# Layer 1 of a two-layer graph kernel: each tile of edges counted once over six nodes, and the counts applied to x in three bf16 parts

**Profile.** How to read it: one execution, slowest core, us unless ns; L and a number is a source line. 1 busy time by engine, 2 the same in 40 slices (tenths; PEclk the granted TensorE clock), 3 DMA queues, 4 the chain that set the end, 5 groups by cost and what they waited for, 6 DMA issues and landing times. The chain is left out here.

```text
span 3870.6 us, 70863 instructions
## 1 busy us (share of the span) xinstructions
PE 2700.1 (70%) x18822; PEld 2066.8 (53%) x18822; DVE 2496.4 (64%) x10750; ACT 1732.0 (45%) x4321; POOL 2447.1 (63%) x2407
## 2 busy tenths in 40 slices
PE   0799999999999999955545555555555555555553
PEld 0466666666666665544545445445555555454552
DVE  8455555555555553477777777767776777777667
ACT  0355555555555555434444444444444444444441
POOL 1665665566666660027777777777777777777773
PEclk6599999999999999777777777777767777767775
DMA  5111111111111110053333333333333333333332
GB/s 98 42 39 39 38 40 38 39 39 38 40 38 39 39 40 0 0 175 106 106 104 105 105 105 104 106 104 104 106 105 105 105 106 105 106 105 104 105 105 61
DMA packets 294706, 299.02 MB, mean 77 GB/s; under 512 B 190796, under 2 KB 228446, under 8 KB 294558
## 3 DMA queue, kind: packets, MB, share of 16 engines
q0 software_dynamic: 102144, 262.56, 23.5%
q1 hardware_dynamic: 190330, 35.62, 5.1%
q10 hardware_dynamic: 2212, 0.60, 0.1%
HBM read 279.17 MB, written 15.18 MB: 76 GB/s over the span
## 5 line engine op out<-in xcount | busy, mean ns | idle before, releaser
L1215 POOL DMA_INDIRECT got<-rows,idx x1624 | 1596.4, 983 | 759.3 <-issue 735.6
L673 POOL DMA_INDIRECT got<-in_x_dram,idx x756 | 827.7, 1095 | 529.8 <-DMA idx<-src_tab 312.0
L1341 PE MATMUL sum_ps<-whot,got 128*128 128x128 f32 x3262 | 608.8, 360 | 505.3 <-ACT whot L1323 505.3
L1341 PEld LDWEIGHTS sum_ps<-whot,got 128*128 128x128 f32 x3262 | 560.6, 266 | 536.7 <-ACT whot L1323 269.3
L1355 PE MATMUL er_ps<-win,hot_t 128*128 128x128 bf16 x4893 | 429.6, 263 | 463.6 <-ACT win L1305 349.0
L1355 PEld LDWEIGHTS er_ps<-win,hot_t 128*128 128x128 bf16 x4893 | 396.8, 122 | 493.5 <-issue 363.4
L864 PE MATMUL c_ps<-right,left 128*128 128x392 bf16 x1728 | 596.7, 345 | 25.9 <-DVE right L778 25.9
L1261 DVE TENSOR_TENSOR s_s<-got,er_ps 128x896 f32<-128x896 f32 x232 | 252.3, 1087 | 481.2 <-DMA got<-rows,idx 476.5
L1323 ACT ACTIVATE whot<-hot,w_s 128x128 f32<-128x128 bf16 x1624 | 499.3, 388 | 7.6
L778 DVE TENSOR_SCALAR right<-codes_f,coded 128x392 bf16<-128x392 f16 x1728 | 430.6, 319 | 0.0
L835 ACT COPY work<-c_ps 128x392 f32<-128x392 f32 x432 | 205.7, 483 | 477.2 <-PE kinds_ps L866 461.8
(11 more groups left out here) (228 smaller groups left out, 3280.5 us busy)
## 6 DMA issues: line engine op xcount, KB each, us to landing
got<-rows,idx POOLq DMA_INDIRECT x1624
got<-in_x_dram,idx POOLq DMA_INDIRECT x756
stage<-packed SPq DMA_DIRECT2D x432, 5.0 KB
win_in<-parts SPq DMA_DIRECT2D x59, 96.0 KB
idx<-src_tab SPq DMA_DIRECT2D x344, 3.5 KB, 2.5
parts<-split SPq DMA_DIRECT2D x13, 384.0 KB, 3.4
rows<-nodes SPq DMA_DIRECT2D x13, 256.0 KB, 3.4
rows<-work SPq DMA_DIRECT2D x13, 256.0 KB, 3.7
```

The lines of the kernel that those rows point to most:

```text
L673: pool.indirect_dma_start(got[:, c, i, :], None, x, bass.IndirectOffsetOnAxis(ap=idx[:, c, i:i + 1], axis=0)).then_inc(gathered[c], 16)
L1215: pool.indirect_dma_start(got[:, c, i, :], None, rows, bass.IndirectOffsetOnAxis(ap=idx[:, c, i:i + 1], axis=0)).then_inc(gathered[c], 16)
L1341: mm = pe.matmul(sum_ps[:, 0:P], got[:, c, i, D:2 * D], whot[:, c % 2, i, :], start=(c == 0 and i == 0), stop=(c == NC - 1 and i == CHUNK ...
```

**Starting point.**

| stretch, us | what runs | PE busy | DVE busy | ACT busy | POOL busy | PEclk |
|---|---|---|---|---|---|---|
| 0 to 100 | preparation | 7.48 | 82.11 | 2.93 | 11.94 | 0.61 |
| 100 to 500 | layer 1 loop | 381.89 | 215.34 | 203.17 | 243.50 | 0.90 |
| 500 to 1000 | layer 1 loop | 500.00 | 286.00 | 271.15 | 309.13 | 1.00 |
| 1000 to 1450 | layer 1 loop, to its end | 450.00 | 257.33 | 244.04 | 275.09 | 1.00 |
| 1450 to 1600 | GRU and what follows | 144.39 | 65.59 | 88.08 | 0.00 | 0.97, 1.00 |
| 1800 to 3000 | layer 2 | 641.79 | 848.06 | 509.81 | 915.97 | 0.74 |

**Reference program.**

```python
# layer 1
src_h = h[src] @ W_msg.T + b_msg
emb = edge_embed[jnp.clip(edge_type, 0, NUM_EDGE_TYPES)]
messages = jax.ops.segment_sum(src_h + emb, dst, num_segments=num_nodes)
h_new = _gru_cell(messages, h[:num_nodes], W_ih, W_hh, b_ih, b_hh)
# layer 2
proj = feat @ fc_weight.T
el, er = proj[src], proj[dst]
e = jnp.sum(jax.nn.leaky_relu(el + er, NEG_SLOPE) * a, axis=-1)
w = jax.nn.sigmoid(e * jax.nn.sigmoid(jnp.sum(el * er, axis=-1)))
neigh_sum = jax.ops.segment_sum(feat[src] * w[:, None], dst, num_segments=N)
```

**Modification.** Layer 1 counts the first 57 of 58 groups, 1596 tiles, each tile once. A tile's `left` has 119 columns for the source modulo 119 and 9 for the edge's type, so one product of 128 by 318 counts sources and types together; `right` has 53 source blocks times 6 targets, counted from the tile's first target. ScalarE copies the counts of 21 tiles side by side as bf16 (126 columns), and 53 products of 393 columns apply them to x, which the preparation has cut into three bf16 parts, with 9 columns for the types. Four f32 products with the one-hot `place` then move the 126 columns to their nodes. Edges that a tile of six nodes doesn't hold are left to the gathering loop, which otherwise runs only the last group; if one edge is left over, it runs all groups. While `c_ps` of one group of 21 is made, the products of the group before are woven in.

```diff
-WIN = 8
-WINS = P // WIN
-WT = 4
-PER = WINS // NC
-RING = 8
-LEFTS = {1: 9, 5: 11, 8: 13, 11: 15}
-CB = 4
-HALF = WINS // 2
-COUNTED = 0.53
+W = 6
+CG = P // W
+ROWS = CG * W
+GB = ROWS // CG
+BATCH = 7
+RING = 2 * BATCH
+CB = 3
...
+    GC = NG - 1
     CT = GC * GROUP
-    NBK = -(-(CT + WT) // P)
+    CGN = CT // CG
+    NBK = -(-CT // ROWS)
     CTX = NBK * P
...
+    LO = P - NT
+    HI = -(-N // LO)
+    HW = HI * W
+    PW = 3 * D + NT
+    XROW = PW + 1
...
+                    for i, (b0, b1) in enumerate(half_b):
+                        dve.wait_ge(hi_cut, i + 1)
+                        dve.tensor_tensor(stage[0:LO, b0:b1, :], stage[0:LO, b0:b1, :],
+                                          x_parts[0:LO, b0:b1, 0:D], ALU.subtract).then_inc(rest_cut, 1)
...
+                    for i, (b0, b1) in enumerate(half_b):
+                        dve.wait_ge(mid_cut, i + 1)
+                        dve.tensor_tensor(x_parts[0:LO, b0:b1, 2 * D:3 * D], stage[0:LO, b0:b1, :],
+                                          x_parts[0:LO, b0:b1, D:2 * D], ALU.subtract).then_inc(lo_cut, 1)
...
+                    dst_w = tiles_i[0:ROWS, 1, :, :]
+                    src_w = tiles_i[0:ROWS, 0, :, :]
+                    shape = [ROWS, NBK, P]
...
+                    dve.tensor_scalar(scaled_i, src_w, 2203.0, None, ALU.mult).then_inc(coding, 1)
+                    dve.wait_ge(coding, 4)
+                    dve.tensor_single_scalar(high_i, scaled_i, 18, ALU.arith_shift_right).then_inc(coding, 1)
+                    dve.wait_ge(coding, 5)
+                    dve.scalar_tensor_tensor(out=low_f, in0=high_i, scalar=-float(LO), in1=src_w,
+                                             op0=ALU.mult, op1=ALU.add).then_inc(low_done, 1)
+                    dve.tensor_tensor(near, dst_w, base_f[0:ROWS, :].unsqueeze(2).to_broadcast(shape), ALU.subtract
+                                      ).then_inc(coding, 1)
+                    dve.tensor_scalar(kind_f, tiles_i[0:ROWS, 2, :, :], 0.0, float(NT - 1), ALU.max, ALU.min
+                                      ).then_inc(kind_done, 1)
+                    dve.wait_ge(head_summed, 2)
+                    dve.tensor_tensor(from_head[0:ROWS, :], base_f[0:ROWS, :], small_ps[0:ROWS, 0:NBK], ALU.subtract
...
+                    dve.scalar_tensor_tensor(out=code_0, in0=high_i, scalar=float(W), in1=near,
+                                             op0=ALU.mult, op1=ALU.add).then_inc(coding, 1)
+                    dve.wait_ge(base_done, 3)
+                    dve.tensor_tensor(away, near, from_head[0:ROWS, :].unsqueeze(2).to_broadcast(shape), ALU.add
+                                      ).then_inc(coding, 1)
+                    dve.tensor_scalar(good, near, float(W), None, ALU.is_lt).then_inc(coding, 1)
+                    dve.wait_ge(coding, 9)
+                    dve.scalar_tensor_tensor(out=good, in0=near, scalar=0.0, in1=good, op0=ALU.is_ge, op1=ALU.mult
+                                             ).then_inc(coding, 1)
+                    dve.wait_ge(coding, 10)
+                    dve.scalar_tensor_tensor(out=good, in0=away, scalar=float(P), in1=good, op0=ALU.is_lt,
+                                             op1=ALU.mult).then_inc(coding, 1)
+                    dve.wait_ge(coding, 11)
+                    dve.scalar_tensor_tensor(out=good, in0=away, scalar=0.0, in1=good, op0=ALU.is_ge, op1=ALU.mult
+                                             ).then_inc(coding, 1)
+                    dve.wait_ge(coding, 12)
+                    dve.scalar_tensor_tensor(out=code, in0=code_0, scalar=1.0, in1=good, op0=ALU.add, op1=ALU.mult
+                                             ).then_inc(code_done, 1)
+                    dve.tensor_reduce(least[0:ROWS, :], good, AX.XY, ALU.min).then_inc(coding, 1)
...
+                    dve.tensor_tensor(trips_f[:], ext_all[:, 2 * NG:2 * NG + 1], upto[:, GC - 1:GC], ALU.mult
+                                      ).then_inc(prep, 1)
+                    dve.tensor_tensor(top[:], upto[:, NG - 1:NG], upto[:, GC - 1:GC], ALU.subtract
+                                      ).then_inc(prep, 1)
...
-                    with every_trip(pool) as k:
...
+                    pool.memset(nodes[:, ft:NTL, :], 0.0).then_inc(nodes_set, 1)
+                    pool.memset(sums[:, 0:NPAD], 0.0).then_inc(zeroed0, 1)
+                    pool.memset(counts[:, 0:NPAD], 0.0).then_inc(zeroed0, 1)
+                    with every_left(pool) as k:
...
+                    def columns_of(g, h):
+                        dve.tensor_copy(now[:, h, :, :], tab[:, :, bass.ds(CG * g, CG)]).then_inc(now_done, 1)
+
+                    def add_group(g, at):
+                        dve.wait_ge(posted, g + 3)
+                        dve.wait_ge(added, 2 * g + 2)
+                        dve.tensor_tensor(sums[:, bass.ds(at, P)], sums[:, bass.ds(at, P)], out_ps[:, 0:P], ALU.add
+                                          ).then_inc(added, 1)
+                        dve.tensor_tensor(counts[:, bass.ds(at, P)], counts[:, bass.ds(at, P)],
+                                          out_ps[0:NT, P:2 * P], ALU.add).then_inc(added, 1)
+
+                    def place_of(g, h):
+                        dve.tensor_scalar(place[0:ROWS, h, :], iota_f[0:ROWS, :],
+                                          column_no[0:ROWS, :, :].rearrange("p b g -> p (b g)")[:, bass.ds(g, 1)],
+                                          None, ALU.is_equal).then_inc(place_done, 1)
+
+                    def base_of(g):
+                        return dve.value_load(base_i[:].rearrange("o b g -> o (b g)")[:, bass.ds(g, 1)],
+                                              min_val=0, max_val=N - 1)
+
+                    def make_pair(k, first):
+                        for h in range(2):
+                            g = 2 * k + h
+                            dve.wait_ge(now_done, g + 1)
+                            if not (first and h == 0):
+                                dve.sem_inc(at_begun, 1)
+                            at = None if first else base_of(g - 2)
+                            for t in range(CG):
+                                n, s = 2 * CG * k + CG * h + t, (CG * h + t) % RING
+                                if t % BATCH == 0:
+                                    if not first or CG * h + t >= RING:
+                                        dve.wait_ge(counted, n - BATCH)
+                                    dve.tensor_tensor(
+                                        left[:, s:s + BATCH, LO:P],
+                                        now[:, h, 2, t:t + BATCH].unsqueeze(2).to_broadcast([P, BATCH, NT]),
+                                        iota_f[:, 0:NT].unsqueeze(1).to_broadcast([P, BATCH, NT]), ALU.is_equal)
+                                dve.tensor_scalar(left[:, s, 0:LO], iota_h[:, 0:LO], now[:, h, 0, t:t + 1], None,
+                                                  ALU.is_equal)
+                                dve.tensor_scalar(right[:, s, :], codes_f[:], now[:, h, 1, t:t + 1], None,
+                                                  ALU.is_equal).then_inc(made, 1)
+                                if t == 2 * BATCH - 1:
+                                    if not (first and h == 0):
+                                        dve.wait_ge(made, CG * g)
+                                    columns_of(g + 1, 1 - h)
+                            if not first:
+                                add_group(g - 2, at)
+                            if not (first and h == 0):
+                                place_of(g - 1, 1 - h)
+
+                    dve.sem_inc(added, 2)
                     dve.sem_inc(body_taken, 1)
-                    dve.sem_inc(stage_used, 2)
+                    columns_of(0, 0)
+                    make_pair(0, True)
+                    dve.wait_ge(zeroed0, 2)
+                    with dve.Fori(1, PAIRS) as k:
+                        make_pair(k, False)
+                    add_group(CGN - 2, base_of(CGN - 2))
+                    place_of(CGN - 1, 1)
+                    add_group(CGN - 1, base_of(CGN - 1))
...
+                    def copy_sums(g, h):
+                        act.wait_ge(applied, g + 1)
+                        act.wait_ge(posted, g + 1)
+                        act.copy(turned_s[0:ROWS, h, :], span_ps[0:ROWS, h, 0:PW]).then_inc(s_copied, 1)
+
+                    def copy_pair(k, first):
+                        for h in range(2):
+                            g = 2 * k + h
+                            for t in range(CG):
+                                n = 2 * CG * k + CG * h + t
+                                act.wait_ge(counted, n + 1)
+                                if t == 0 and not first:
+                                    act.wait_ge(applied, g - 1)
+                                act.copy(cols_sb[:, h, :, t * W:(t + 1) * W],
+                                         c_ps[:, (CG * h + t) % CB, 0:HW].rearrange("p (h d) -> p h d", d=W)
```

(177 more changed lines are left out.)

733 lines of the change are left out of this document (299 added, 434 removed).

**Estimate beforehand.** The prediction took TensorE to bound the layer 1 loop before and after: 1350 us less 1003, 35 and 20 leaves 292 us saved, with GRU and layer 2 unchanged. It forecast 3575 us, range 3480 to 3700, faster 0.93.

**Effect.** Change in run time: -9.3%.

The changed kernel takes 3514.6 us (median; 3508.1 to 3519.9), the kernel before 3873.87 us beside it: ratio 0.9072, 95% interval 0.9063 to 0.9082, 359 us less. The profiled execution took 3511.49 us, its span is 3509.7 us.

A forecast was written before the change was run, and what follows sets the result against it.

The forecast's parts named there:

- TensorE sets the pace: Layer 1 loop: TensorE is busy without a gap from 500 to 1450 us and still binds after the change.
- A group of 21 tiles takes 13.2 us: Changed layer 1 loop, TensorE: products of 2.9, 9.1 and 0.9 us make 12.9 us, 13.2 with a short wait.
- VectorE and ScalarE stay below: Changed layer 1 loop: VectorE needs about 10 to 11 us a group, ScalarE's copies 10.1 us, both under TensorE.
- The new loop takes 1003 us and 35 us around it: Changed layer 1: 76 groups times 13.2 is 1003 us, plus 35 us for filling, draining and the last gathered body.
- The preparation grows by 20 us: Preparation before the layer 1 loop, which also cuts x into parts, grows by some 20 us.
- The old loop takes 27 trips of 50 us, 1350 us: Layer 1 loop of the kernel before: 27 trips at 50 us each take 1350 us, which the change takes away.
- 292 us saved: Whole kernel: 1350 less 1003, 35 and 20 leaves 292 us; GRU and layer 2 stay as they are.
- The way to end slower: Gathering loop: one tile spanning more than six nodes makes it run all 57 groups again, 2280 us, ending near 5850 us.
- some 9 us of waits a body: Gathering loop: each group costs 28 gathers of 1.1 us and some 9 us of waits, 40 us.
- The milder miss: Changed layer 1 loop: alternating count and apply products cost more from start to start than in a row; range's upper part.
- its rate per column: TensorE bf16 products: layer 2's row of equal shapes, 21 of 128 columns in 1.17 us, gives 0.435 ns per column.

**Why the prediction was right, and where its terms missed.**

The main cause of the measured 359 us is that the change took the 9-column types products out from between the 128-column count products. With those products left in place and only widened to 128 stationary columns, the old kernel took 3557.05 us, 320 us less; with one 9-column product put back behind each count product, the changed kernel took 3872.75 us, as long as the kernel before. Of the 320 us, 297 are 27 trips of 39.0 instead of 50.0 us, and some 12 come from the first trip, in which the clock rose to full speed by 124 us and not at 179 us. The remaining 39 us or so (359 less 320) are the rest of the change taken together: no run separates them. The rows price parts of it. Making each count product of the changed kernel twice cost 191 us, so counting once is worth something of that size; against it, the 27 groups that had been gathered cost TensorE 0.57 us a tile (a type and a row product from start to start), and a counted tile costs 0.62 us (13.0 us for 21).

Point by point, what the prediction held:

- TensorE sets the pace in the old loop and in the new one. Right: it has no idle time from 500 to 1000 us of the changed kernel, and doubling its count products lengthened the run by 191 us.
- A group of 21 tiles takes 13.2 us, from 0.435 ns a column, four f32 products and a short wait. It took 12.98 and 13.06 us.
- VectorE and ScalarE stay below, at up to 11 and 10.1 us a group. Right: they are busy 71% and 69% of the time, 9.2 and 9.0 us of 13.0.
- The new loop takes 1003 us and 35 us around it, 1038 us. It took 1041.7 us, and part of that agreement is luck: 76 groups at 13.02 us are 990 us, and filling, draining and the last gathered body took 52 us. TensorE worked on that body from 1107 to 1133 us, at a granted clock of 0.50.
- The preparation grows by 20 us. This term missed: it grew by 1.6 us. The work that went (of it, 28 us of VectorE's for the windows of targets) weighed nearly as much as the code and the parts of x that came; no run takes the two apart.
- The old loop takes 27 trips of 50 us, 1350 us. This is the step that failed most: it took 1401.5 us. A steady trip did take 50 us, but the sum charged the new loop with its fill and drain and gave the old one none. Its first count product began 26.7 us after its block did (118.1 against 91.4 us). Its first trip then ran at half clock, with 59.8 us from its first count product to its first f32 `span_ps` product at 177.9 us, where the second trip took 39.1 us (189.7 to 228.8), 21 us less. I had read the loop's end at 1450 us, where the gathers end in the trace; TensorE worked on to 1492.9 us. The sum had 292 us saved, which is 3581 us, 6 us over the 3575 us that was forecast; the profiled spans differ by 360.9 us. The 68.9 us between are these 51.5 us, the 18.4 us of the preparation and 2.7 us by which the rest of the kernel became shorter, less the 3.7 us by which the new loop was longer than forecast.
- The way to end slower, a tile of more than six nodes that sends all groups through the gathering loop, didn't happen: GpSimd did nothing in the new loop from 150 to 1100 us. Its price had some 9 us of waits a body; the row has 19.4 us of idle time for 28 gathers (427.5 us for 616), of which 8.0 us are marked as issue, so the 9 us don't follow from it, and no run tests them.
- The milder miss, that products alternating between count and apply would cost more, didn't happen either: 128 and 126 columns alternate at 0.14 and 0.17 us a product.

The prediction saw that the old count product with its small types product cost 0.38 us and took it as a fact without a reason. So it got the saving's size, 292 us of 359, from the difference of two sums, but not its cause: by its rate per column a product of 8 columns behind each count product would have cost next to nothing, and 1596 of them, with 9 stationary columns, cost 358 us.

**What to carry to other kernels.**

When two products alternate, compare the distance from start to start with the columns of the two; if it is longer, look at the stationary widths before thinning the work. Between 128-column products a 9-column one cost about 0.2 us here, widened to 128 it cost 0.03 to 0.05 us: load unread columns, put the narrow operand into spare columns of the wide one (as the 119 and 9 here), or issue products of one width in a row. And charge the old loop with its own fill and drain, and its own time at the lower clock, when it is compared with a new one.

**What the runs showed of the hardware that was not expected.**

GpSimd's memsets held up VectorE's 16-bit one-hots at the start of the changed loop. The timeline of all engines there:

```profile
93.46 5.64 POOL L680 MEMSET sums<- 128x6656 f32 x1
93.47 0.22 DVE L726 TENSOR_TENSOR left<-now,iota_f 128x63 bf16<-128x63 f32 x1
...
93.62 5.53 DVE L730 TENSOR_SCALAR left<-iota_h,now 128x119 bf16<-128x119 f16 x1
93.78 5.45 DVE L732 TENSOR_SCALAR right<-codes_f,now 128x318 bf16<-128x318 f16 x1
...
99.04 5.77 POOL L681 MEMSET small_rows<- 9x6656 f32 x1
99.15 5.71 DVE L730 TENSOR_SCALAR left<-iota_h,now 128x119 bf16<-128x119 f16 x1
...
104.86 0.23 DVE L730 TENSOR_SCALAR left<-iota_h,now 128x119 bf16<-128x119 f16 x1
...
105.01 0.29 DVE L732 TENSOR_SCALAR right<-codes_f,now 128x318 bf16<-128x318 f16 x1
```

The one-hots of the first two pairs (L730 and L732) last until the memset beside them ends, 5.45 to 5.71 us where they take 0.23 and 0.29 us alone; the one VectorE operation of another kind there, the TENSOR_TENSOR with two inputs, took 0.22 us beside the memset. TensorE's count products come in a row only from 105.00 us, by estimate some 11 us later than without the memsets. No run moved the memsets. The Trainium skill, page "SBUF — State Buffer", section Who interferes with whom, says that VectorE in a two-port mode and GpSimd block each other for a whole instruction, and names tensor_scalar among the operations that can enter one; the trace agrees in that the TENSOR_SCALARs were held for the length of the memsets.

TensorE's clock stayed at its lower level in the old loop's first trip, although the records show it busy. Stretches of the kernel before (columns: time, length, then busy us and count for PE, PEld, DVE, ACT, POOL; granted clock, DMA share, GB/s):

```profile
170.00:178.00 8.00, 8.00 (x29) 4.78 (x29) 0.00 (x0) 0.53 (x2) 4.72 (x5) 0.50 0.18 50
178.00:190.00 12.00, 12.00 (x101) 11.73 (x100) 6.17 (x20) 9.38 (x25) 6.88 (x7) 0.93 0.16 37
```

Of the changed kernel:

```profile
115.00:120.00 5.00, 5.00 (x31) 3.80 (x30) 5.00 (x27) 3.13 (x8) 3.78 (x5) 0.92 0.21 52
```

And of the kernel before with the types products widened to 128 columns, in the old order:

```profile
110.00:120.00 10.00, 2.50 (x15) 1.30 (x16) 6.43 (x22) 4.22 (x11) 7.87 (x8) 0.50 0.24 53
120.00:130.00 10.00, 8.03 (x49) 4.67 (x47) 9.68 (x34) 5.89 (x16) 7.56 (x9) 0.84 0.25 57
```

Before, the granted clock was 0.50, 1.2 GHz, from 118 to 179 us, while wide and narrow products alternated, and rose once the f32 span products ran in a row from 177.9 us. After, it was at 0.92 from 115 to 120 us, when the apply products had begun. With the widened products it was at 1.00, 2.4 GHz, by 124 us, in the middle of the first trip, and with the products of one shape in a row it was too. (With the widened ones it fell once more, for some 7 us between 130 and 140 us, when TensorE had had almost nothing to do from 128 to 130 us.) In the changed kernel with a 9-column product put back behind each count product it was 0.50 from 110 to 122 us, with TensorE busy, some 4 us into the apply products. Once up, the clock stayed at 1.00 in the old loop, with the same alternation of wide and narrow products, from 500 to 1450 us.

By these profiled executions, one of each kernel, the narrow products cost twice in the old loop: 0.17 us a pair at the higher clock, and about 12 us in the first trip by a later rise of the clock. Why the clock rose later beside them isn't shown.
